# Loading the first four pieces in two halves each in an eight-core transformer kernel

**Trace summary.** How to read it: one execution, slowest core, us unless ns; L and a number is a source line. 1 busy time by engine, 2 the same in 40 slices (tenths; PEclk the granted TensorE clock), 3 DMA queues, 4 the chain that set the end, 5 groups by cost and what they waited for, 6 DMA issues and landing times.

```text
span 437.4 us, 9123 instructions; the slowest of 8 cores (431.7 to 437.4 us)
## 1 busy us (share of the span) xinstructions
PE 421.4 (96%) x3190; PEld 395.7 (90%) x3190; DVE 334.2 (76%) x777; ACT 303.1 (69%) x776; POOL 122.9 (28%) x163
## 2 busy tenths in 40 slices
PE   8898999999999999999999999999989999999993
PEld 8898999999998999999999999889889889999893
DVE  2689776878878888888999889989998665545037
ACT  4668776687866689798878886989799854332240
POOL 0225222000210227044062074324472322505000
PEclk9989999999999999999999999999999999999999
DMA  7822512151321066616470639046470641000002
GB/s 229 293 107 102 189 52 94 30 188 49 108 87 50 1 168 194 145 49 141 164 191 1 142 85 250 21 107 182 114 227 24 190 147 50 0 2 1 0 8 89
DMA packets 18029, 46.75 MB, mean 107 GB/s; under 512 B 2752, under 2 KB 3520, under 8 KB 17984
## 3 DMA queue, kind: packets, MB, share of 16 engines
q1 hardware_dynamic: 17984, 46.17, 36.0%
HBM read 32.53 MB, written 1.05 MB: 77 GB/s over the span
## 4 chain that ended last, share of the span: by engine, by line
PE 76%; DVE 12%; DMA 5%; issue 2%; ACT 2%; SPq 2%; DVEq 0%; ACTq 0%
PE job L286 45%; PE out L830 8%; PE probsT L660 7%; PE scores L286 5%; PE probsT L286 4%; DMA rows_sb<-in_acts 3%; PE scores L785 3%; PE scores L807 2%; PE job L660 2%; DVE pT_lo L1222 2%; DVE scores L1209 2%; DMA pack<-nat 2%; SPq L645 1%; DVE nat L1154 1%; ACT probs L966 1%
## 5 line engine op out<-in xcount | busy, mean ns | idle before, releaser
L286 PE MATMUL job<-region,ring 128*128 128x256 f32 x960 | 127.3, 287 | 2.2 <-DVE region L1035 2.0
L286 PEld LDWEIGHTS job<-region,ring 128*128 128x128 f32 x960 | 120.2, 193 | 3.6 <-issue 1.5
L1045 POOL TENSOR_TENSOR ring<-stage,ring 128x1024 fp32r<-128x1024 f32 x25 | 60.3, 2422 | 74.0 <-ACT ring L902 74.0
L1222 DVE TENSOR_TENSOR pT_lo<-probsT,pT_hi 128x512 fp32r<-128x512 f32 x96 | 64.9, 684 | 9.3 <-ACT pT_hi L975 8.5
L975 ACT ACTIVATE pT_hi<-probsT 128x512 fp32r<-128x512 f32 x96 | 56.8, 601 | 16.6 <-PE probsT L660 8.5
L966 ACT ACTIVATE probs<-scores,neg_max 128x256 f32<-128x256 f32 x128 | 59.6, 477 | 6.3 <-DVE neg_max L1209 4.4
L660 PE MATMUL probsT<-ident,probs 128*128 128x128 f32 x384 | 56.3, 273 | 0.0
L830 PE MATMUL out<-pT_hi,region 128*128 128x256 f32 x192 | 52.2, 297 | 3.2 <-DVE pT_lo L1222 3.2
L1209 DVE CUSTOM_DVE_ANT_0 scores<-scores,mask_add 128x256 f32<-128x256 f32 x128 | 51.5, 443 | 0.1
L1081 POOL COPY inv_rep<-inv_sum 128x512 f32<-128x512 f32 x16 | 12.8, 799 | 137.9 <-DVE inv_sum L1218 117.9
L286 PE MATMUL job<-ring,region 128*128 128x256 f32 x384 | 51.2, 285 | 0.0
(11 more groups left out here) (146 smaller groups left out, 737.9 us busy)
## 6 DMA issues: line engine op xcount, KB each, us to landing
stage<-in_w SPq DMA_DIRECT2D x47, 512.0 KB, 3.7
pack<-nat SPq DMA_DIRECT2D x96, 128.0 KB, 2.4
rows_sb<-in_rows SPq DMA_DIRECT2D x3, 768.0 KB, 6.7
stage<-in_acts SPq DMA_DIRECT2D x4, 512.0 KB, 4.2
rows_sb<-in_acts SPq DMA_DIRECT2D x2, 512.0 KB, 11.9
x<-in_x SPq DMA_DIRECT2D x2, 512.0 KB, 12.4
out<-x SPq DMA_DIRECT2D x4, 256.0 KB, 2.0
rows_sb<-in_w SPq DMA_DIRECT2D x1, 512.0 KB, 9.7
```

The costliest lines, as they stand in the source:

```text
L286: mm = pe.matmul(out, lhs[a], rhs[b], start=first and n == 0, stop=last and n == 2)
L1045: ins = eng.tensor_tensor(lo[:, rest], raw[:, rest], hi[:, rest], ALU.subtract)
L1222: dve.tensor_tensor(pT[1][:, g % 2, :, :], two(probsT_ps[g % 2]), pT[0][:, g % 2, :, :], ALU.subtract).then_inc(s_pT_lo, 1)
```

**Starting point.**

| what | before |
|---|---|
| time, median of 3 | 435.27 us |
| profiled execution: its own time | 439.15 us |
| its span | 437.4 us (core 0; the eight cores 431.7 to 437.4) |
| TensorE busy | 421.4 us (96%) |
| VectorE, ScalarE busy | 334.2 us (76%), 303.1 us (69%) |
| granted clock, mean of a core | 0.994 (core 0) to 0.998 |
| load queue q1 | 17984 packets, 46.17 MB |

**Computes.**

```python
# x: (16,256,512), context: (16,256,512)
var = mean(x * x, axis=-1)
q = split_heads(x * rsqrt(var + 1e-6) * norm_w @ wq)   # layer 0
k, v = split_heads(ctx @ wk), split_heads(ctx @ wv)
x = x + merge_heads(softmax(q @ k.T) @ v) @ wo
x = layernorm(x + mha(x, x, mask_qk))                  # layer 1
x = layernorm(x + mha(x, ctx, mask_k))
x = layernorm(x + linear(relu(linear(x, w1, b1)), w2, b2))
```

**Patch.** Each of the first four pieces is loaded by two transfers of half the columns (256 KB each), the first half counted on a semaphore of its own. The order of the issues changes as the first line shows, and each half's copy and subtraction wait for their own half.

```diff
-FIRST_LOADS = "p0 p1 cols p2 p3 p4 x0 p5 p6 p7 x1"
+FIRST_LOADS = "p0a p1a p0b p1b p2a cols p3a p2b p3b p4 x0 p5 p6 p7 x1"
...
+        s_first_half = [sem(f"s_first_half{n}") for n in range(NSPLIT)]
...
+        def wait_piece(eng, p, half):
+
+            _, loaded, n = stage_of(p)
+            if PIECES[p] in SPLIT and half == 0:
+                eng.wait_ge(s_first_half[p], 16)
+            else:
+                eng.wait_ge(loaded, n)
...
-                sp.dma_start(place, src).then_inc(loaded, 16)
+                part = {"a": slice(0, PIECE // 2), "b": slice(PIECE // 2, PIECE), None: slice(0, PIECE)}[half]
+                sp.dma_start(place[:, part], src[:, part]).then_inc(s_first_half[p] if half == "a" else loaded, 16)
...
             def piece_hi(p):
                 name = PIECES[p]
-                raw, loaded, n = stage_of(p)
-                act.wait_ge(loaded, n)
+                raw = stage_of(p)[0]
+                wait_piece(act, p, 0)
...
                     for c in range(KC):
                         sl = slice(c * UF, (c + 1) * UF)
+                        if c == 2:
+                            wait_piece(act, p, 1)
...
                         act.activation(hi[:, 0:PIECE // 2], raw[:, 0:PIECE // 2], ACT.Copy).then_inc(s_whi, 1)
+                        wait_piece(act, p, 1)
...
         def piece_lo(eng, p, done):
-            raw, loaded, n = stage_of(p)
-            eng.wait_ge(loaded, n)
+            raw = stage_of(p)[0]
+            wait_piece(eng, p, 0)
...
                     if name in SPLIT and c == 2:
+                        wait_piece(eng, p, 1)
                         eng.wait_ge(s_whi, hi_count(p, 1))
...
                     eng.tensor_tensor(lo[:, first], raw[:, first], hi[:, first], ALU.subtract).then_inc(done, 1)
+                    wait_piece(eng, p, 1)
                     eng.wait_ge(s_whi, hi_count(p, 1))
```

More of the change, by code:

```diff
@@ L577, in _, with load_piece @@
         def _(sp):
-            def load_piece(p):
+            def load_piece(p, half=None):
                 if p >= NEARLY:
@@ L606, in _ @@
                     sp.dma_start(X[b][:, :, :], x_v[b]).then_inc(s_x[b], 16)
+                elif load[-1] in "ab":
+                    load_piece(int(load[1:-1]), load[-1])
                 else:
```

**After the run.** About level: a run takes 0.33% more time than it did.

With the change the kernel takes 436.9 us (median of 11 runs, 436.14 to 438.89) against 435.26 us of the kernel before on the same chip (11 runs). The ratio is 1.0033, with a 95% interval of 1.0018 to 1.0049: slower by 1.4 us (0.0033 x 435.3); the two medians lie 1.6 us apart. The forecast had been 435.2 us and no change. The profiled execution took 437.92 us, its slowest core is core 6.

A forecast was written before the change was run, and what follows sets the result against it. Core 0, the slowest, was taken to set the time through its wait for xT1: 435.27 - 0.5 (q0 starts earlier) + 0.5 (longer wait for xT1), nothing in sum; forecast 435.2 us, range 433.6 to 436.9.

The forecast's parts named there:

- p3a lands after 1.5 MB instead of 2 MB, but ScalarE first does the second half of q0, landed after 1.75 MB: about 0.6 us earlier: At the wait for xT0 on core 0: earlier landings let the matmuls of q0 start perhaps 0.5 us earlier.
- that term of the sum: The start of q0's matmuls on core 0, entered as 0.5 us earlier, that is minus 0.5 us.
- The first matmuls do not gain, the warm-up transposes and fills keep the engine until 9.2 us: At the kernel's start: k0's low parts end at 8.31 us, but 40 transposes and two fills hold the engine until 9.2.
- Core 0 is the slowest and waits for xT1, so a start won is lost again: Before q1 on core 0: the 1.37 us wait for xT1 grows by the 0.5 us won; core 0 sets the time.
- The sum of nothing: On core 0, q0 starting 0.5 us earlier and a 0.5 us longer wait for xT1 cancel.
- the assumption that the load of xT1 would stay in place: In the load queue: xT1 still takes 14.83 us from issue to landing, as many bytes standing ahead of it as before.
- The strongest way to end slower: the clock falls deeper, or the halves drag the queue; about 436.8 us: Longer xT1 wait deepens core 0's clock fall (0.84 in 20 to 24 us), or xT1 lands 1 us late; slower: 0.27.
- the chance of ending slower, 0.27: For the whole kernel: slower 0.27, against 0.43 for within 0.2% and 0.30 for faster by over 0.2%.

**Why the prediction was wrong.**

The pieces are named as in the diff: p0 (cT0, the first context), p1 (k0, weights), p2 (q0, weights) and p3 (xT0, the first activations) are the first four, "a" and "b" their halves; p5 is xT1, the activations of the second batch; cols is a small load between them. The matmuls named k0, q0, v0 and q1 come in this order.

**The main cause of the result: the halves of a weight piece and of an activation piece alternate in the load queue.** The same eight halves and cols took 1.0012 of the time before when the two halves of a piece stood side by side, "piece order" (interval 1.0000 to 1.0025), and 1.0040 alternating (1.0028 to 1.0051), cols standing in the same place. With only the third and fourth piece halved it was 0.9998 in piece order and 1.0042 with two neighbouring transfers swapped. Of the 0.33% (1.4 us) that the change costs, the alternation is therefore about two thirds. The rest, about 0.12% or 0.5 us with an interval down to nothing, remains when all four pieces are halved in piece order; it seems to belong to the first two pieces, since halving only the other two in piece order cost nothing; no run halved the first two alone in piece order, and costs of the pairs do not add up here (alternated alone, the first two cost 0.23%, the other two 0.51%, both together 0.33%).

**"p3a lands after 1.5 MB instead of 2 MB, but ScalarE first does the second half of q0, landed after 1.75 MB: about 0.6 us earlier": this step failed.** It took the rate of the queue as given and counted bytes. p3a did land earlier, at 11.4 us in the mean where the whole of p3 had landed at 11.8; but the second half of q0, for which ScalarE waits first, landed at 12.2, later than 2 MB before and not 0.6 us earlier. With the change the first MB had landed at 8.6 us in the mean of the cores instead of 7.4, and the second at 13.1 instead of 11.8; the cores got 663 KB each between 2 and 6 us where they had got 1026 KB. The matmuls of q0 started at 15.0 us instead of 13.9 in the mean, 1.1 us later and not 0.5 us earlier: that term of the sum had the wrong sign.

**"The first matmuls do not gain, the warm-up transposes and fills keep the engine until 9.2 us": true, and half of the question.** They could lose. They had 0.9 us of slack on core 0 (low part of k0 at 8.31, start at 9.2), none on cores 2 and 7, where the engine already waited 0.5 and 0.3 us. After the change the second half of cT0 stands third in the queue, ScalarE needs it ahead of the first half of k0, and cores 1, 2, 5 and 6 idled 1.4 to 1.9 us before the first matmul of k0. In the mean of the cores these matmuls started at 10.2 us instead of 9.2.

**"Core 0 is the slowest and waits for xT1, so a start won is lost again": a reading of an untypical execution.** The profiled execution took 439.15 us where the median was 435.27, 3.9 us more. Its slowest core had a fall of the clock and a chain through the load of xT1, and such cores are rare: in 22 later executions of the kernel before, the slowest core ended at 433.7 us in the mean, not at 437.4, and only 2 cores showed a mean clock under 0.994. In the profiled execution itself only cores 0 and 7 waited for xT1 (1.37 and 1.25 us), and the clock fell on core 0 alone; what the cores share is the wait for xT0, 0.9 us in the mean. The case does come back: in the profiled execution of the change with cols one place earlier, core 7 waited 1.37 us before q1, its clock fell to 0.57 in 24 to 28 us, and that execution took 440.27 us against a median of 437.06. The sum of nothing rested on that core, and on the assumption that the load of xT1 would stay in place; it landed at 18.5 us instead of 17.7 in the mean, and on core 0 at 17.5 instead of 18.9.

**"The strongest way to end slower: the clock falls deeper, or the halves drag the queue; about 436.8 us": in part what happened.** The queue did suffer, and xT1 landed 0.8 us late in the mean. The clock fell too, but not where this rival had it (core 0, at the longer wait for xT1): it fell on cores 1 and 2 within 12 to 16 us, after waits for k0, where it had fallen on core 0 within 20 to 28 us. That its price came within 0.1 us of the measured 436.9 is therefore luck in part; the chance of ending slower, 0.27, was too low. How a late load becomes time can be read on core 2: k0's 24 matmuls took 4.63 us instead of 3.14, 1.5 us more, at a mean clock of 0.61 over 12 to 16 us after an idle time of 1.66 us. On core 6, the slowest of the profiled execution, it was waiting alone: idle 1.86 us before k0 and 0.51 before v0, which began at 19.7 us, with a clock of 1.00. The two levels are 1.2 and 2.4 GHz, so such a mean says that most of the stretch ran at the lower one. Nine cores in 11 executions of the change had a mean clock under 0.994 over the run, which a fall early in it brings about; alternating only the third and fourth piece gave 25 in 10 and 8 in 4, only the first two 15 in 10, piece order 1 in 7, 0 in 9 and 0 in 10. The Trainium skill (TensorE: Matmul & The Clock Gate, What's actually happening) has the two levels and ties them to how busy the array has been; the traces agree in that each fall looked at follows an idle time on the same core, but not every such idle time is followed by a fall. The fall explains part of the loss only: in 12 executions of the change with cols one place earlier the middle core ended 0.9 us later than before (433.6 against 432.6), the slowest 1.8 us (435.5 against 433.7), and 7 of the 12 had a core under 0.994.

**Rivals that fell.** Conversion in piece order, as the cause of the slowest core's loss: with the halves converted in order of arrival q0 started at 13.7 us, yet the kernel took 1.0046, because the second halves still came late and q0 stopped for them after its first matmuls (1.95 us on the last core). The middle core, though, then lost 0.5 us instead of 0.9. The number of issues: 7 transfers instead of 5 ahead of the fifth piece cost nothing when the third and fourth piece were the halved ones, in piece order (0.9998 and 0.9993). The place of the small transfer cols: nothing (0.9993, 1.0040). Short rows (2 KB instead of 4) being slow only in the first microseconds: with p0 and p1 whole and the alternation behind them the loss was larger, 1.0051; and with all four halved in piece order only 764 KB came between 2 and 6 us, for 1.0012.

**What stays open.** Why the queue or its landings suffer from the alternation: the weights are the same for all cores and the activations are not, the sources lie apart, for p2 and p3 the places do too, and no run separated these. Nor did the landings of one profiled execution always show the loss: with only p2b and p3a swapped the mean landing was that of piece order and only the spread over the cores was wide, 11.0 to 13.0 us. Nor is it known how much of the loss belongs to the queue and how much to the order in which ScalarE converts and q0 needs the halves: conversion in order of arrival was tried only with all four pieces halved.

**What to carry to other kernels.**

Splitting a load into halves so that work starts sooner can pay only if the halves land in the order in which they are needed and the queue's rate holds. Here no split gained clearly (the best ratio is 0.9993, interval 0.9982 to 1.0003): halves of one piece kept side by side cost 0 to 0.12%, and the same halves alternated between two pieces cost 0.23 to 0.51%. When a stage has slack, ask what the change takes from it, not only what it fails to give; and compare the profiled execution's own time with the median before building on its slowest core.

**What was not expected of the hardware.**

- Bytes ahead in the queue do not tell when a transfer lands. The first half of k0, 0.5 MB into the queue, landed at 6.4 us on core 2 after the change; the next 256 KB took until 8.6.
- Two transfers of 64 partitions were worse than one of 128: 0.6 us an issue against 0.43, 0.94 MB against 1.15 MB in the same 4 us on core 2, and 0.63% on the kernel.
- The granted clock fell to a mean of 0.57 to 0.61 over 4 us on cores that had idled 1.4 to 2.4 us just before, while core 1 of the kernel before idled 1.67 us and kept 1.00, and so did core 6 after the change (1.86 us) and core 3 with only the third and fourth piece alternated (2.45 us).
- Orders of the same transfers within the first 5 us of issue moved a kernel of 435 us by 2.3 us (1.0051 - 0.9998).
